# Four stages of a gated stack: three merged into one pipeline over pairs of tiles, the quantized one rewritten

## The edit

`experts_phase` and `attention1_phase` give way to one `early_phase`, written without loops on the chip. A round u works on pair u of tiles in the routed experts, pair u - 1 in the attention, pairs u - 2 and u - 3 in the two halves of the dense layer. Scores are normalized x times `g_t`, the product of both weights, times ctx: only one projection (of ctx) is left, and parts that a softmax cancels are dropped. The means of Wq's rows are taken off, and 1 is added to x on turning. The up products run in BF16 with the parts of the middle rows stacked. The quantized stage takes pairs too, folds its two normalizations into one factor, drops the clamps, and moves the first product's scaling to VectorE.

```diff
+def early_phase(nc, env, d):
...
+            def weights_product(m):
...
+                for c in range(KC):
+                    for i, (a, b) in enumerate(PASSES):
+                        last = nc.tensor.matmul(bank("g", m)[:], w[a][:, 1, c, m * P:(m + 1) * P], w[b][:, 0, c, :],
+                                                start=(c == 0 and i == 0), stop=(c == KC - 1 and i == 2))
...
+            def project_keys(i):
...
+                for c in range(KC):
+                    for j, (a, b) in enumerate(PASSES):
+                        last = nc.tensor.matmul(bank("key", i)[:], g_t[a][:, c, m * P:(m + 1) * P],
+                                                env.ct[b][:, c, n * W:(n + 1) * W], start=(c == 0 and j == 0),
+                                                stop=(c == KC - 1 and j == 2))
...
+            def out0(u):
...
+                    nc.tensor.matmul(bank("o0", t)[:], mid0_t[:, t % 2, :], up0[0][:], start=True, stop=False)
+                    nc.tensor.matmul(bank("o0", t)[:], mid0_t[0:R0, t % 2, :], up0[1][0:R0, :], start=False, stop=True)\
+                        .then_inc(full["o0"], 1)
...
+            def attend(u):
...
+                    for i, (a, b) in enumerate(PASSES):
+                        last = nc.tensor.matmul(bank("oA", t)[:], pt[a][:, t % 2, :], c16[b][:, u % 2, t % 2, :],
+                                                start=(i == 0), stop=(i == 2))
...
+            for u in range(U + 3):
+                now, v, p, w_ = u < U, u - 1, u - 2, u - 3
+                if now:
+                    turn("t0", u)
+                if 0 <= w_ < U:
+                    dense_part(2 * w_)
+                if now:
+                    first0(u)
+                if 0 <= w_ < U:
+                    turn_mid("mF", w_, mid1_ready, mid1)
+                    dense_part(2 * w_ + 1)
+                    out1(w_)
+                if 0 <= v < U:
+                    turn("tA", v)
+                fill(fill_first.get(u, []))
+                if now:
+                    turn_mid("m0", u, mid0_ready, mid0)
+                if 0 <= v < U:
+                    score(v)
+                if now:
+                    out0(u)
+                if 0 <= p < U:
+                    turn("tF", p)
+                fill(fill_last.get(u, []))
+                if 0 <= v < U:
+                    turn_mid("mA", v, probs_ready, probs)
+                if 0 <= p < U:
+                    first1(p)
+                if 0 <= v < U:
+                    attend(v)
...
 def quantized_phase(nc, env, d):
...
-                for t in range(ST):
-                    nc.vector.tensor_scalar(h[:, 0, t, :], h[:, 0, t, :], inv[:, 0, t:t + 1], QMAX, ALU.mult,
-                                            ALU.min).then_inc(l_front, 1)
-                for t in range(ST):
-                    dve.wait_ge(l_front, at + 7 + t + 1)
-                    nc.vector.tensor_scalar(h[:, 0, t, :], h[:, 0, t, :], -QMAX, ROUND, ALU.max, ALU.add)\
-                        .then_inc(fr_rounded, 1)
...
+                nc.vector.tensor_scalar(ve[:, u % 2, :], mv[:, u % 2, :, 1], 1.0 + EPS, EPS * EPS, ALU.mult, ALU.add)\
+                    .then_inc(ve_ready, 1)
...
+                for k in range(2):
+                    tile = h[i][:, u % 2, k, :]
+                    nc.vector.tensor_scalar(tile, tile, inv[i][:, k:k + 1], ROUND, ALU.mult, ALU.add)\
+                        .then_inc(rounded[i], 1)
...
+            def first(u):
...
+                    nc.vector.scalar_tensor_tensor(h[1][:, u % 2, t % 2, :], o_ps[0][t % 2][:], s[0][:, u % 2, t % 2:t % 2 + 1],
+                                                   w_srow[:, 0, :], ALU.mult, ALU.mult).then_inc(first_out, 1)
...
+            for u in range(1, U + 2):
+                if u < U:
+                    front(u)
+                if u + 1 < U:
+                    moments(u + 1)
+                if u <= U:
+                    first(u - 1)
+                if u >= 2:
+                    middle(u - 2)
...
-PHASES = ("a0", "f0", "a1", "f1", "a2", "f2", "a3", "f3")
+PHASES = ("a0", "a1", "a2", "f2", "a3", "f3")
...
-                if "f0" in phases:
-                    experts_phase(nc, env, d, "f0", 16, True, 4.0, 4)
                 if "a1" in phases:
-                    attention1_phase(nc, env, d)
-                if "f1" in phases:
-                    experts_phase(nc, env, d, "f1", 8, False, 2.0, 5)
+                    early_phase(nc, env, d)
```

More of the change, by code:

```diff
@@ L995, in attention1_phase @@
-        RING = 2 * KC + ST
-        block = ctx.enter_context(nc.Block())
+        q_col = sb("q_col", [P, KC])
+        bk = [sb(f"bk{part}", [P, KC], BF16) for part in range(2)]
+        g_t = [sb(f"g_t{part}", [P, KC, D], BF16) for part in range(2)]
+        c_vec = sb("c_vec", [P, KC])
+        c_f = sb("c_f", [P, 2, 2, D])
+        c16 = [sb(f"c16{part}", [P, 2, 2, D], BF16) for part in range(2)]
+        down0 = sb("down0", [P, KC, R0 + E_])
+        up0_f = sb("up0_f", [P, D])
+        up0 = [sb(f"up0{part}", [P, D], BF16) for part in range(2)]
@@ new lines, in early_phase @@
+        down1_f = sb("down1_f", [P, KC, R1 + E_])
+        down1 = [sb(f"down1{part}", [P, KC, R1 + E_], BF16) for part in range(2)]
+        up1_f = sb("up1_f", [K1, D + 2])
+        up1 = [sb(f"up1{i}", [K1, D], BF16) for i in range(3)]
+        dense_f = sb("dense_f", [P, KC, D])
+        dense = [sb(f"dense{part}", [P, KC, D], BF16) for part in range(2)]
+        earlier = sb("earlier", [P, E_, E_])
+        STAGES = ("0", "A", "F")
+        by_stage = lambda n, shape: {i: sb(f"{n}{i}", shape) for i in STAGES}
@@ new lines, in early_phase @@
+        minus_half = sb("minus_half", [P, 2])
+        pace = sb("pace", [P, 1])
+        stats = sb("stats", [P, 2, 6])
+        mv = sb("mv", [P, 2, 2])
+        neg_mean, var_eps, rstd, shift = map(lambda n: by_stage(n, [P, 2, 2]), ("neg_mean", "var_eps", "rstd", "shift"))
+        tiles = by_stage("tiles", [P, 2, D])
+        xt0 = sb("xt0", [P, 2, KC, P])
+        xt_a = [sb(f"xt_a{part}", [P, 2, KC, P], BF16) for part in range(2)]
+        xt_f = [sb(f"xt_f{part}", [P, 2, KC, P], BF16) for part in range(2)]
@@ new lines, in early_phase @@
+        mid0_high = sb("mid0_high", [P, 2, R0], BF16)
+        mid1_high = sb("mid1_high", [P, 2, R1], BF16)
+        mid0_t = sb("mid0_t", [P, 2, P], BF16)
+        mid1_t = sb("mid1_t", [P, 2, P], BF16)
+        mx_a = sb("mx_a", [P, 2])
+        den_a = sb("den_a", [P, 2])
+        rden_a = sb("rden_a", [P, 2])
+        sc = sb("sc", [P, 2, S])
+        probs = sb("probs", [P, 2, P])
+        pt = [sb(f"pt{part}", [P, 2, P], BF16) for part in range(2)]
+        o = sb("o", [P, 2, D])
+        ring = [ctx.enter_context(nc.psum_tensor(f"e_ring{b}", [P, D], F32)) for b in range(BANKS)]
@@ new lines, in early_phase @@
+        high = {i: sem(f"high_{i}") for i in ("g", "key", "tA", "tF", "mA")}
+        out = {i: sem(f"out_{i}") for i in KINDS}
+        block = ctx.enter_context(nc.Block())
+        fill_first = {0: [("g", m) for m in range(KC)] + [("c", 0)]}
+        fill_last = {0: [("key", m) for m in range(KC)]}
+        for s in range(1, 2 * NS - 1):
+            first = KC * ((s + 1) // 2) + (0 if s % 2 else 2)
+            fill_first[s] = [("key", first)]
+            fill_last[s] = [("key", first + 1)]
@@ new lines, in pair @@
+        def pair(kind, u):
+            return [(kind, 2 * u), (kind, 2 * u + 1)]
+        order = []
+        for u in range(U + 3):
+            now, v, p, w_ = u < U, u - 1, u - 2, u - 3
+            on = [0 <= i < U for i in (v, p, w_)]
+            order += pair("t0", u) if now else []
+            order += [("oF", 2 * w_)] if on[2] else []
+            order += [("s0", u)] if now else []
+            order += [("mF", w_), ("oF", 2 * w_ + 1)] if on[2] else []
+            order += pair("tA", v) if on[0] else []
+            order += fill_first.get(u, [])
+            order += [("m0", u)] if now else []
+            order += [("sA", v)] if on[0] else []
+            order += pair("o0", u) if now else []
+            order += pair("tF", p) if on[1] else []
+            order += fill_last.get(u, [])
+            order += [("mA", v)] if on[0] else []
+            order += [("sF", p)] if on[1] else []
+            order += pair("oA", v) if on[0] else []
@@ L998, in _, with bank, wait_bank @@
+        at = {key: i for i, key in enumerate(order)}
+        def bank(kind, i):
+            return ring[at[kind, i] % BANKS]
+        def wait_bank(pe, kind, i):
+            before = at[kind, i] - BANKS
+            if before >= 0:
+                kind, i = order[before]
+                pe.wait_ge(out[kind], i + 1)
         @block.sync
@@ new lines, in _ @@
+            rows = d["ctx"].rearrange("(u k p) d -> u p k d", p=P, k=2)
+            for u in range(2):
+                sp.dma_start(c_f[:, u], rows[u]).then_inc(c_in[u], 16)
+            sp.dma_start(down1_f[:], d["f1_down"]).then_inc(f1_in, 16)
```

(290 more changed lines are left out.)

939 lines of the change are left out of this document (464 added, 475 removed).

## The program it belongs to

```python
x = x + tanh(g_xattn[0]) * L0_xattn(ln(x), ctx)
# routed experts: best 2 of 4, rank 16
logits = h @ router_w.T                     # 4 experts
gates = softmax(top-2 of logits, the others -inf)
delta = einsum('te,teo->to', gates, einsum('ter,eor->teo', einsum('tf,erf->ter', h, A), B)) * 4.0
x = x + tanh(g_ffn[0]) * delta
# single-head attention of 64 tokens on the batch's 64 rows of ctx
Q = h @ Wq.T + bq;  K = ctx @ Wk.T + bk     # both 512 x 512
attn = softmax(Q @ K.T * 512 ** -0.5)
x = x + tanh(g_xattn[1]) * (attn @ ctx)
# dense layer and 4 softly gated experts of rank 8
y = h @ W.T + b + sum over e of gates[e] * 2.0 * (h @ A[e].T) @ Bm[e].T
x = x + tanh(g_ffn[1]) * y
x = x + tanh(g_xattn[2]) * L2_xattn(ln(x), ctx)
# quantized: both operands of both products rounded to 127 steps of their row
q(a) = clip(round(a / s), -127, 127) * s,  s = max(|a|) / 127 of the row, at least 1e-8
h = ln(ln(x)) * gamma + beta
h = gelu(q(h) @ q(w1).T + b1)
x = x + tanh(g_ffn[2]) * (q(h) @ q(w3).T + b3)
x = x + tanh(g_xattn[3]) * L3_xattn(ln(x), ctx)
x = x + tanh(g_ffn[3]) * L3_ffn(ln(x))
```

## The kernel as it stood

| what | value |
|---|---|
| measured, median of 3 | 2894.09 us |
| the profiled execution's own time | 2895.36 us |
| its span | 2893.5 us |
| mean granted TensorE clock | 0.917 of full speed |
| TensorE busy (matmul) | 2413.9 us, 83% |
| VectorE busy | 1990.7 us, 69% |
| ScalarE busy | 1273.5 us, 44% |
| GpSimd busy | 1110.7 us, 38% |
| routed experts, attention, dense layer | 1104 to 1502 us of the span |
| quantized stage | 1778.5 to 1992.5 us of the span |

### One profiled run, no edit

One profiled execution on the slowest core, in us unless ns is written; L12 is line 12 of the kernel. 1 busy time (PEld: TensorE's weight loads), 2 busy tenths in 40 slices (PEclk: granted clock), 3 DMA queues, 4 the chain that ended last, 5 costly groups with the idle time before them and its releaser, 6 DMA issues. The chain is left out here.

```text
span 2893.5 us, 43554 instructions
## 1 busy us (share of the span) xinstructions
PE 2413.9 (83%) x16488; PEld 1308.1 (45%) x16488; DVE 1990.7 (69%) x3100; ACT 1273.5 (44%) x2438; POOL 1110.7 (38%) x880
## 2 busy tenths in 40 slices
PE   2899999999999997777677885232889888699999
PEld 2555555555555555444334542110444444334444
DVE  6677676767767664544545776993888887597765
ACT  3443444444344441222113433442677766356665
POOL 1323243332324210100114441565456555366666
PEclk9999999999999996599788997665999999799999
DMA  4000100000000000100000000001000000120000
GB/s 168 22 37 1 39 13 26 38 2 37 1 38 20 12 1 5 51 27 3 17 25 29 5 4 22 0 0 52 18 20 23 16 19 5 34 99 15 15 16 15
DMA packets 25349, 71.60 MB, mean 25 GB/s; under 512 B 3074, under 2 KB 11906, under 8 KB 22842
## 3 DMA queue, kind: packets, MB, share of 16 engines
q1 hardware_dynamic: 25146, 68.87, 6.7%
HBM read 63.62 MB, written 4.19 MB: 23 GB/s over the span
## 5 line engine op out<-in xcount | busy, mean ns | idle before, releaser
L524 PE MATMUL a_ring<-a_w,a_ot 128*128 128x512 bf16 x1536 | 344.2, 381 | 0.0
L450 PE MATMUL a_ring<-x_high,a_w 128*128 128x512 bf16 x1024 | 316.2, 380 | 0.0
L2637 PE MATMUL f_ring<-f_xt,f_wgu 128*128 128x512 bf16 x896 | 232.4, 381 | 1.8 <-ACT f_part L2710 0.7
L2800 DVE SCALAR_TENSOR_TENSOR f_part<-f_ring,f_s_cols,f_part 128x512 f32<-128x512 f32 x224 | 167.9, 749 | 89.8 <-ACT f_part L2710 86.7
L524 PEld LDWEIGHTS a_ring<-a_w,a_ot 128*128 128x128 bf16 x1536 | 145.9, 98 | 175.1 <-issue 9.7
L392 POOL TENSOR_TENSOR a_q_r<-a_q_se,a_minus_half 128x16 f32<-128x16 f32 x32 | 92.8, 2900 | 329.0 <-DVE a_q_se L706 329.0
L2710 ACT ACTIVATE f_part<-f_ring,f_s_cols 128x512 f32<-128x512 f32 x224 | 153.2, 685 | 118.2 <-PE f_ring L2637 118.2
L2574 POOL TENSOR_TENSOR f_part<-f_part 128x512 f32<-128x512 f32 x112 | 159.5, 1424 | 118.3 <-DVE f_part L2800 118.3
L450 PE MATMUL a_ring<-x_low,a_w 128*128 128x512 bf16 x512 | 194.6, 380 | 0.0
L434 PE MATMUL a_ring<-a_w,ctx_high 128*128 128x256 bf16 x1024 | 172.8, 276 | 24.9 <-DVE a_w L743 21.7
L2650 PE MATMUL f_out<-f_wd,f_h 128*128 128x512 bf16 x672 | 180.9, 379 | 3.2 <-POOL f_h L2579 3.2
(11 more groups left out here) (329 smaller groups left out, 5783.0 us busy)
## 6 DMA issues: line engine op xcount, KB each, us to landing
staged<-in_w SPq DMA_DIRECT2D x8, 2560.0 KB, 9.6
staged<-in_f_w SPq DMA_DIRECT2D x14, 768.0 KB, 4.1
x_res<-in_x SPq DMA_DIRECT2D x4, 1024.0 KB, 9.0
ctx_f<-in_ctxT SPq DMA_DIRECT2D x4, 1024.0 KB, 15.8
a_c_rows<-in_ctx SPq DMA_DIRECT2D x4, 1024.0 KB, 5.5
a_rows_f<-in_ctx SPq DMA_DIRECT2D x16, 256.0 KB, 3.0
a_ct<-in_ctxT SPq DMA_DIRECT2D x16, 256.0 KB, 2.8
out_x<-x_res SPq DMA_DIRECT2D x16, 256.0 KB, 2.0
```

Source lines behind the costliest of these rows:

```text
L450: last = nc.tensor.matmul(out[:], wg[a][:, cols:cols + HD0], env.xt[b][:, c, (k % NS) * W:(k % NS + 1) * W], start=(c == 0 and i == 0), st ...
L524: last = nc.tensor.matmul(out[:], ot[a][:, h, t * P:(t + 1) * P], wg[b][:, WO0 + h * D:WO0 + (h + 1) * D], start=(h == 0 and i == 0), stop ...
L2637: last = nc.tensor.matmul(bank(key)[:], wgu[:, c, i, k * P:(k + 1) * P], xt[p][:, n % 2, k, :], start=(p == 0), stop=(p == 1))
L2800: nc.vector.scalar_tensor_tensor(acc, bank(key)[:], s_cols[:, s % C3, i, k:k + 1], acc, ALU.mult, ALU.add).then_inc(dve_out, 1)
```

## Forecast, written ahead of the run

It saw no engine full in the first stretch, where engines wait for each other, and VectorE bounding the quantized stage. 2894 - 128 - 59 gave about 2707 us, between 2650 and 2785.

## On the chip

Change in run time: -7.2%.

The kernel takes 2685.32 us (median; 2685.12 to 2687.07), 209 us less than the 2894.29 us of the kernel before in the same comparison: ratio 0.928, 95% interval 0.9267 to 0.9292. The profiled execution's span is 2683.4 us.

| part of the span, us | before | after | difference |
|---|---|---|---|
| loading and first attention | 1103.8 | 1102.5 | -1.2 |
| routed experts, attention, dense layer | 399.5 | 245.1 | -154.4 |
| grouped attention | 275.9 | 276.8 | +0.8 |
| quantized stage | 215.4 | 159.2 | -56.2 |
| the last two stages | 898.9 | 899.8 | +0.9 |

The account below looks back on a forecast made before the run.

Parts of the forecast that it names:

- TensorE as the engine to count, at 230 us: Merged stretch of routed experts, attention and dense layer: TensorE, busy 307 us before, keeps roughly 230 us.
- the projection of x against the product of the weights: Merged stretch: 192 matmuls in 45.4 us give way to 48, about 11 us; 34 us less.
- the up products: Merged stretch: FP32 products with up weights (26.1 and 18.0 us) become 48 BF16 matmuls, about 12 us; 32 less.
- the attended rows: Merged stretch: this TensorE work of 22.8 us becomes 48 matmuls as well; 11 us less.
- the rest I take as it is: Merged stretch: TensorE work outside the three named reductions was taken as unchanged, leaving roughly 230 us.
- the fifth step: Quantized stage: the fifth round of the front goes, one of several removals leaving an estimated 120 us of VectorE work.
- The merged stretch at 270 us, 128 less: Routed experts, attention, dense layer (398 us): stages fill each other's waits over eleven rounds instead of eight; 270 us.
- The quantized stage at 155 us, 59 less: Quantized stage (214 us, VectorE bounding with 184): less VectorE work and overlapping rounds, with start and drain, give 155 us.
- VectorE's busy time: Quantized stage: 184 us of VectorE before, estimated at 120 us after removals, with the first product's scaling moved to it.
- TensorE's waits for rounded tiles: Quantized stage: these waits shrink as rounds overlap; no separate size given.
- GpSimd goes on stretching VectorE's passes: Quantized stage: VectorE passes stay at over twice undisturbed time (1074 against 481 ns), GpSimd keeping four passes a tile.
- The way to end slower: Merged stretch: gaps from short VectorE and ScalarE links halve TensorE's clock, stretch 450 us, kernel 2906 us; slower 0.03.

## Looking back

### Why the prediction was right in its direction, and where its terms were off

The main cause of the 209 us is the merged stretch (routed experts, attention, dense layer), which fell by 154 us (399 to 245), in two parts that the runs separate. With the three stages shifted apart (each starts when the one ahead has done all pairs), and everything else as in the changed kernel, the stretch took 327 us. So 82 us of the gain are overlap and 72 are what the change does without it. Of the 82, 47 are waits of TensorE (99 to 53 us) and 35 are its busy time: the same instructions were busy 228 us at a mean clock of 0.76 and 192 us at 0.91. The 72 us are matched by TensorE's work: busy 307 us before and 228 with the stages apart at nearly the same clock (0.79 and 0.76), with 92 and 99 us of waits. Putting 144 key matmuls and the FP32 routed up product back into the stages apart cost 40 us, most of the 49 us by which TensorE's busy time grew. How the remaining pieces share the rest of the 72 us was not tried one by one.

**TensorE as the engine to count, at 230 us.** Right in kind, too high: 192 us. The three terms that the prediction named came to 71 us where it put 77: the projection of x against the product of the weights 45.4 to 12.4 us (33 less, forecast 34), the up products 44.1 to 15.1 (29, forecast 32), the attended rows 22.8 to 13.5 (9, forecast 11). The step that failed is "the rest I take as it is": the rest fell by about 44 us. Most of that is the router (with the down products), from 32.1 to 17.1 us, and the turning of tiles, from 47.0 to 28.9, 33 us together; the other groups share what is left, and the keys rose from 41 to 46. In the kernel before the two were (groups of the stretch, then the window of its routed part):

```profile
L142 PE MATMUL f_norm_turned<-ident,f_norm_tiles 128*128 128x128 f32 x160 | 33.8, 381 | 19.6 <-DVE f_norm_tiles L126 15.1 <-DVE f_norm_xt L133 4.5
L867 PE MATMUL f_a<-f_down,f_norm_xt 128*128 128x68 f32 x160 | 32.1, 393 | 3.5 <-ACT f_norm_xt L149 3.5
...
L142 PE MATMUL a_norm_turned<-ident,a_norm_tiles 128*128 128x128 f32 x80 | 13.2, 307 | 16.5 <-DVE a_norm_tiles L126 8.8 <-DVE a_norm_xt L133 7.7
```

```profile
1104.00:1203.00 99.00, 79.93 (x288) 57.00 (x288) 52.92 (x158) 17.33 (x34) 7.35 (x18) 0.57 0.02 5
```

Two causes stand in the counts. The kernel before prepared a fifth step of four tiles that nothing used (240 turns and 160 router matmuls against 192 and 128); at 0.20 us each that is an estimated 16 of the 33 us. And one router matmul took 0.20 us in the routed part at a clock of 0.57, and 0.13 in the merged stretch at 0.91. The prediction named the fifth step in the quantized stage and overlooked it here.

**The merged stretch at 270 us, 128 less.** It took 245, 154 less. The forecast left 40 us of waits and start on top of 230; 53 us stayed on top of 192. So two errors partly cancelled: TensorE's busy time was put 38 us too high, for want of the higher clock and of the fifth step, and its waits 13 us too low. That the total came within 22 us owes something to this.

**The quantized stage at 155 us, 59 less.** It took 159, 56 less. VectorE's busy time was put at 120 and is 129; it fell by 54 us and the stage by 56. TensorE's waits for rounded tiles shrank as forecast, from 118 to 60 us. That VectorE sets most of the stage, not all, shows in a run with the clamps back: 14.5 us more of VectorE made the stage 9 us longer. The other pieces of this rewrite were not tried one by one, so how they share the 56 us stays open.

**GpSimd goes on stretching VectorE's passes,** said to be at more than twice their undisturbed time. It stayed at about twice: the two passes over rows took 1.50 and 1.35 us on average, where one undisturbed takes 0.70. With a quarter of GpSimd's passes left out (the addition of a bias), the first of the two took 0.74 us and the kernel 14 us less.

**The way to end slower,** a clock at half through the gaps that the short links of each round leave, did not come true in the overlapped kernel (0.94 in the middle of the stretch). It is a real mechanism, though: with the stages apart the clock of the routed part was 0.52, near the 0.57 that it had before the change.

### What to carry to other kernels

When several dependent stages over the same tiles each leave TensorE waiting, let a later stage of an earlier tile fill the gap: here this paid twice, in TensorE's waits (47 us) and, mostly through its clock, in its busy time (35 us). Before summing removed matmuls, count the instructions of every group before and after, the ones that "stay" too: a step prepared for nothing hides in a loop's last round. Where GpSimd and VectorE both pass over SBUF, a pass on GpSimd is not free even if GpSimd has room: 23 us of its passes taken away gave 14 us of time, since VectorE had been held up by them.

### What the runs showed of the hardware

With the same instructions in the stretch, TensorE's clock changed with their order. With the stages shifted apart TensorE was busy 38.5 of sixty us in the routed part, with a wait of about 3.2 us in each round of 13 us, and was granted 0.50, that is 1.2 GHz; in the overlapped rounds from 1137 to 1330 us it was busy 159.5 of 193 us and was granted a mean of 0.94, most of the time 2.4 GHz. The Trainium skill, page "TensorE: Matmul & The Clock Gate", section "What's actually happening", says that the throttled state is the default and activity releases it. The busier window agrees; in the other the clock stayed at 0.50, although TensorE was busy for 38.5 of the 60 us.

VectorE and GpSimd hold each other's passes up. In the kernel after, the timelines of VectorE and of GpSimd (start, us) show the same pair of shift passes beside GpSimd and alone:

```profile
1656.41 3.42 DVE L2275 SCALAR_TENSOR_TENSOR f_h<-f_h,f_rr,f_reps 128x512 f32<-128x512 f32 x2
...
1671.50 1.40 DVE L2275 SCALAR_TENSOR_TENSOR f_h<-f_h,f_rr,f_reps 128x512 f32<-128x512 f32 x2
```

```profile
1654.22 3.39 POOL L2100 TENSOR_TENSOR f_h<-f_h,f_reps 128x512 f32<-128x512 f32 x2
1657.58 1.71 POOL L2095 TENSOR_TENSOR x_res<-x_res,f_reps 128x512 f32<-128x512 f32 x1
...
1668.52 1.45 POOL L2095 TENSOR_TENSOR x_res<-x_res,f_reps 128x512 f32<-128x512 f32 x1
1677.24 0.71 POOL L2091 TENSOR_TENSOR f_rr<-f_ve,f_minus_half 128x2 f32<-128x2 f32 x1 [7.27 <-DVE f_ve L2248]
```

From 1656.4 GpSimd is at work and the pair takes 3.42 us; from 1671.5 it is idle (1669.97 to 1677.24) and the pair takes 1.40. GpSimd's pass at 1657.58 took 1.71 us beside them; one with VectorE idle, at 1763.15, took 1.26. VectorE's pass that reads one operand from PSUM took 741 to 751 ns in all its 16 turns. The Trainium skill, page "SBUF — State Buffer", section "SBUF: two separate sides", calls the pair of ports that both engines use an exclusive lock held for a whole instruction, which GpSimd's instructions ask for, and VectorE's in a 2-port mode or, against a GpSimd instruction that reads SBUF, with two SBUF inputs. The 3.42 and 1.40 us of the shift pair, with two SBUF inputs, and the untouched PSUM pass agree. The scaling pass with one SBUF input was stretched too (a pair took 2.66 us beside GpSimd and 0.88 alone); which mode it ran in, no run here shows. Not expected was how much hangs on the moment at which the passes meet: with the clamps back, 32 more VectorE passes, the shift passes shrank from 23.4 to 15.3 us, since most of them then started after GpSimd's had ended.
